# State-space stage of a six-stage network: du*B and the scan taken over both states at once, with four PSUM banks for du*B and du read from SBUF

## The reference, cut to the stage that changes

The network has six blocks (RWKV, cross-attention, mixture of experts, state-space, feature-map attention, quantised FFN), each followed by a residual sum and a layer norm. Only the state-space block changes: four layers of it, on four sequences of 512 tokens, 512 inner channels, 16 states per channel, all float32. Each layer computes

## Time and profile before

| | |
|---|---|
| median of 3 runs | 3507.62 us (3505.36 to 3519.59) |
| span of the profiled execution | 3514.7 us |
| busy over the whole span | TensorE 82%, VectorE 78%, GpSimd 60%, ScalarE 55% |
| first and last scan start at | 1304.0 us and 3092.5 us |
| VectorE's scans in the stage | 1024, of 1182 to 1222 ns |
| GpSimd's idle time before h*C | 165.3 us, ended by the scan in 165.1 of it |

### The profile page before, as it was taken

How to read it: one execution, slowest core, us unless ns; L and a number is a source line. 1 busy time by engine, 2 the same in 40 slices (tenths; PEclk the granted TensorE clock), 3 DMA queues, 4 the chain that set the end, 5 groups by cost and what they waited for, 6 DMA issues and landing times. The chain is left out here.

```text
span 3514.7 us, 49666 instructions
## 1 busy us (share of the span) xinstructions
PE 2880.8 (82%) x18383; PEld 1572.3 (45%) x18386; DVE 2727.0 (78%) x4601; ACT 1948.6 (55%) x3313; POOL 2093.7 (60%) x1175
## 2 busy tenths in 40 slices
PE   8968888666599459999999999999999999658633
PEld 3437787533477323344444444344443444234412
DVE  4566777755311229999999999999999999967598
ACT  2343344533111047678877788778877788425244
POOL 0015565322300308899999999999999999922100
PEclk9877888788699779999999999999999999979856
DMA  1000000000333234445444454444544444420000
GB/s 52 0 1 4 4 4 4 8 22 0 132 131 130 53 106 144 156 153 175 155 154 153 158 172 157 153 154 158 170 159 155 151 158 146 156 75 1 23 4 21
DMA packets 120573, 343.64 MB, mean 98 GB/s; under 512 B 14875, under 2 KB 45554, under 8 KB 119570
## 3 DMA queue, kind: packets, MB, share of 16 engines
q1 hardware_dynamic: 114450, 331.91, 27.9%
q0 software_dynamic: 3072, 6.00, 0.9%
q10 hardware_dynamic: 2816, 2.62, 0.2%
HBM read 328.21 MB, written 14.68 MB: 98 GB/s over the span
## 5 line engine op out<-in xcount | busy, mean ns | idle before, releaser
L2126 POOL TENSOR_TENSOR mb_h<-mb_h,mb_BC 128x1024 f32<-128x1024 f32 x512 | 1216.9, 2398 | 165.3 <-DVE mb_h L2418 165.1
L2418 DVE TENSOR_TENSOR_SCAN mb_h<-mb_dA,mb_bx 128x512 f32<-128x512 f32 x1024 | 1187.8, 1201 | 18.4 <-ACT mb_dA L2281 18.4
L2514 PE MATMUL mb_y<-mb_h,ident 128*128 128x512 f32 x2048 | 951.4, 606 | 115.2 <-POOL mb_h L2126 115.1
L2281 ACT ACTIVATE mb_dA<-mb_delta,mb_A 128x511 f32<-128x511 f32 x1024 | 659.5, 712 | 180.7 <-DVE mb_h L2418 177.3
L2514 PEld LDWEIGHTS mb_y<-mb_h,ident 128*128 128x128 f32 x2048 | 374.2, 191 | 655.1 <-issue 394.4
L2414 DVE TENSOR_TENSOR mb_bx<-mb_du,mb_BC 128x512 f32<-128x512 f32 x1024 | 650.1, 680 | 1.9 <-ACT mb_du L2225 1.9
L250 PE MATMUL mb_p<-mb_xT,mb_in_w 128*128 128x512 f32 x512 | 238.1, 609 | 19.9 <-ACT mb_sz L2185 13.8
L250 PE MATMUL mb_p<-mb_upad,mb_convd 128*128 128x512 f32 x512 | 225.0, 592 | 0.8 <-ACT mb_upad L2173 0.8
L1830 DVE TENSOR_TENSOR me_h<-me_s,me_p 128x320 f32<-128x320 f32 x64 | 31.2, 487 | 219.8 <-ACT me_s L1807 219.8
L756 POOL COPY rs_vs<-rw_v 128x256 f32<-128x256 f32 x16 | 9.4, 585 | 301.3 <-PEq L81 237.5
L1784 POOL DMA_INDIRECT me_y<-expert_results,slot x32 | 30.9, 966 | 257.7 <-DMA expert_results<-me_oe 248.2
(11 more groups left out here) (452 smaller groups left out, 5518.2 us busy)
## 6 DMA issues: line engine op xcount, KB each, us to landing
mb_BC<-mamba_BC SPq DMA_DIRECT2D x256, 1024.0 KB, 5.2
me_W<-in_L_ffn_W SPq DMA_DIRECT2D x24, 1024.0 KB, 9.2
mb_in_w<-in_L_attn_in_proj_w SPq DMA_DIRECT2D x4, 1024.0 KB, 4.9
mb_convd<-in_mamba_taps SPq DMA_DIRECT2D x4, 1024.0 KB, 7.3
expert_rows<-me_zero SPq DMA_DIRECT2D x1, 2560.0 KB, 10.6
x<-in_x SPq DMA_DIRECT2D x4, 512.0 KB, 5.6
me_xe<-expert_rows SPq DMA_DIRECT2D x8, 256.0 KB, 10.6
expert_results<-me_oe ACTq DMA_DIRECT2D x8, 256.0 KB, 7.5
```

The source lines that it names most:

```text
L2126: tt(hk, hk, buffer(k, it)[:, 1, :, :], ALU.mult).then_inc(*pos(f"hc_{k}{part}"))
L2281: i = av(dA[k % 2][:, c, s, 1:], delta[:, it % 2, mc, 1:], ACT.Exp, scale=A[:, MC * layer(it) + mc, n:n + 1])
L2418: nc.vector.tensor_tensor_scan(h[k % NBUF][:, c, s, :], dA[k % 2][:, c, s, :], bx[s][:, :], 0.0, ALU.mult, ALU.add).then_inc(*dvs(f"sc{s}_ ...
L2514: i = mm(ybank[c][:, :], m.ident[:, :], h[k % NBUF][:, c, s, :], start=False, stop=e == HALF - 1 and s == SU - 1)
```

```diff
--- before.py
+++ after.py
@@ -1927,11 +1927,11 @@
         dA = [sb(f"mb_dA{i}", [P, CU, SU, T]) for i in range(2)]
         h = [sb(f"mb_h{i}", [P, CU, SU, T]) for i in range(NBUF)]
         ln = ln_buffers(sb, "mb_ln", TPB)
-        sums, deviations = sb("mb_sums", [P, TPB]), sb("mb_deviations", [P, TPB, D])
+        sums, deviations = sb("mb_sums", [P, TPB]), lnv[:, 0:CU, :].rearrange("p c t -> p (c t)").rearrange("p (q n) -> p q n", q=TPB)
+        late_rate = sb("mb_late_rate", [P, CU, T])
         fln = [ln_buffers(sb, f"mb_fln{i}", 2 * TPB) for i in range(2)]
         ybank = [pb(f"mb_y{i}", [P, 512]) for i in range(CU)]
-        du = [pb(f"mb_du{i}", [P, 512]) for i in range(CU)]
-        bx = [pb(f"mb_bx{i}", [P, T]) for i in range(SU)]
+        bx = [pb(f"mb_bx{i}", [P, SU, T]) for i in range(CU)]
         bank = [pb(f"mb_p{i}", [P, 512]) for i in range(2)]
         CB, DTB = 0, 1
         HALF = UN // 2
@@ -1946,8 +1946,8 @@
         pps = signal("tensor_s", "D0 " + " ".join(f"y{k}" for k in us[:HALF]) + " D1 " + " ".join(f"y{k}" for k in us[HALF:]))
         acf = signal("scalar_f", f"xT {each('u')} {each('v')} pr {each('d')} ze ln mx {each('z')}")
         acs, act_ = signal("scalar_s", per("dA")), signal("scalar_t", "res lnmean lnvar lnsqrt")
-        dvf, dvs = signal("vector_f", "zs"), signal("vector_s", per("bx0", "bx1", "sc0", "sc1"))
-        acd, acy, pog = signal("scalar_d", "sh0 sq0 sh1 sq1 du0a du0b du1a du1b"), signal("scalar_y", "y0 y1"), signal("gate", "gate0 gate1")
+        dvf, dvs = signal("vector_f", "zs"), signal("vector_s", " ".join(f"bx_{k}a bx_{k}b sc_{k}a sc_{k}b" for k in us))
+        acd, acy, pog = signal("scalar_d", "sh0 sq0 sh1 sq1"), signal("scalar_y", "y0 y1"), signal("gate", "gate0 gate1")
         dvt = signal("vector_t", "lnrstd")
         pof, pol, pos, pot = signal("rate", "ll0 pl0 dl0 du0 pl1"), signal("rate_late", "ll1 dl1 du1"), signal("pool_s", per("hc")), signal("affine", "ln0 ln1 lw lb", B)
         dve2, act2 = Steps(sem("mb_vector2"), "res " + LN_VECTOR), Steps(sem("mb_scalar2"), LN_SCALAR)
@@ -2091,7 +2091,9 @@
                 def rate_input(j, half, steps):
                     b = blocks(half)
                     po.wait_ge(*steps.at(f"dl{half}", j))
-                    tt(poly[:, b, :], delta[:, j % 2, b, :], u[:, j % 2, b, :], ALU.mult).then_inc(*steps(f"du{half}"))
+                    if half:
+                        po.wait_ge(*dvs.at(f"bx_{UN - 1}b", j - 1))
+                    tt(late_rate[:, :, :] if half else poly[:, b, :], delta[:, j % 2, b, :], u[:, j % 2, b, :], ALU.mult).then_inc(*steps(f"du{half}"))
 
                 def gate(it, half):
                     po.wait_ge(*acy.at(f"y{half}", it))
@@ -2121,7 +2123,7 @@
                     for k in us:
                         wait_bc(po, k, it)
                         for c, part in enumerate("ab"):
-                            po.wait_ge(*dvs.at(f"sc1_{k}{part}", it))
+                            po.wait_ge(*dvs.at(f"sc_{k}{part}", it))
                             hk = h[k % NBUF][:, c, :, :]
                             tt(hk, hk, buffer(k, it)[:, 1, :, :], ALU.mult).then_inc(*pos(f"hc_{k}{part}"))
                         if k == 0:
@@ -2211,18 +2213,12 @@
 
                 def softplus3(j, half):
                     a.wait_ge(*dvf.at("zs", j))
-                    a.wait_ge(*acd.at("du1b", j - 1))
+                    if half == 0:
+                        a.wait_ge(*dvs.at(f"bx_{HALF - 1}b", j - 1))
                     square = poly[:, blocks(half), :]
                     av(square, z[:, blocks(half), :], ACT.Square, scale=3.0 ** -0.5, bias=shift[:, 1:2]).then_inc(*acd(f"sh{half}"))
                     a.wait_ge(*acd.at(f"sh{half}", j))
                     av(square, square, ACT.Identity, bias=shift[:, 3:4]).then_inc(*acd(f"sq{half}"))
-
-                def inputs(it, half):
-                    kb, tb = before(half * HALF, it, 1)
-                    a.wait_ge(*(pol if half else pof).at(f"du{half}", it))
-                    for c, part in enumerate("ab"):
-                        a.wait_ge(*dvs.at(f"bx1_{kb}{part}", tb))
-                        av(du[c][:, :], poly[:, half * CU + c, :], ACT.Copy).then_inc(*acd(f"du{half}{part}"))
 
                 def copy_y(it, half):
                     a.wait_ge(*pps.at(f"y{HALF * half + HALF - 1}", it))
@@ -2243,6 +2239,8 @@
                     a.wait_ge(*pot.at("ln1", turn - 1))
                     av(ln.mv[:, :, 0], sums[:, :], ACT.Copy, scale=1.0 / D).then_inc(*act_("lnmean"))
                     a.wait_ge(*act_.at("lnmean", turn))
+                    if turn + 2 < TURNS:
+                        a.wait_ge(*pof.at("dl0", turn + 2))
                     for q in range(TPB):
                         i = av(deviations[:, q, :], row(turn, q), ACT.Square, scale=-1.0, bias=ln.mv[:, q, 0:1], accum_out=ln.mv[:, q, 1:2])
                     i.then_inc(*act_("lnvar"))
@@ -2275,13 +2273,11 @@
                             a.wait_ge(*(pol if half else pof).at(f"dl{half}", it))
                         kb, tb = before(k, it, 2)
                         for c, part in enumerate("ab"):
-                            a.wait_ge(*dvs.at(f"sc1_{kb}{part}", tb))
+                            a.wait_ge(*dvs.at(f"sc_{kb}{part}", tb))
                             for s in range(SU):
                                 mc, n = half * CU + c, e * SU + s
                                 i = av(dA[k % 2][:, c, s, 1:], delta[:, it % 2, mc, 1:], ACT.Exp, scale=A[:, MC * layer(it) + mc, n:n + 1])
                             i.then_inc(*acs(f"dA_{k}{part}"))
-                        if k % HALF == 0:
-                            inputs(it, half)
                         if it == 0 and k == 0:
                             for c in ms:
                                 silu_z(0, c)
@@ -2405,18 +2401,20 @@
                         kb, tb = before(k, it, NBUF)
                         v.wait_ge(*pps.at(f"y{kb}", tb))
                         wait_bc(v, k, it)
+                        if k % HALF == 0:
+                            v.wait_ge(*(pol if half else pof).at(f"du{half}", it))
+                        rates = late_rate if half else poly
+                        kp, tp = before(k, it, 1)
                         for c, part in enumerate("ab"):
-                            kp, tp = (k, it) if c else before(k, it, 1)
-                            if k % HALF == 0:
-                                v.wait_ge(*acd.at(f"du{half}{part}", it))
-                            for s in range(SU):
-                                v.wait_ge(*dvs.at(f"sc{s}_{kp}{'ab'[1 - c]}", tp))
-                                tt(bx[s][:, :], du[c][:, :], buffer(k, it)[:, 0, s, :], ALU.mult).then_inc(*dvs(f"bx{s}_{k}{part}"))
+                            v.wait_ge(*dvs.at(f"sc_{kp}{part}", tp))
+                            tt(bx[c][:, :, :], rates[:, c:c + 1, :].broadcast_to([P, SU, T]), buffer(k, it)[:, 0, :, :],
+                               ALU.mult).then_inc(*dvs(f"bx_{k}{part}"))
+                        for c, part in enumerate("ab"):
                             v.wait_ge(*acs.at(f"dA_{k}{part}", it))
-                            for s in range(SU):
-                                v.wait_ge(*dvs.at(f"bx{s}_{k}{part}", it))
-                                nc.vector.tensor_tensor_scan(h[k % NBUF][:, c, s, :], dA[k % 2][:, c, s, :], bx[s][:, :], 0.0,
-                                                             ALU.mult, ALU.add).then_inc(*dvs(f"sc{s}_{k}{part}"))
+                            v.wait_ge(*dvs.at(f"bx_{k}{part}", it))
+                            join = lambda r: r.rearrange("p s t -> p (s t)")
+                            nc.vector.tensor_tensor_scan(join(h[k % NBUF][:, c, :, :]), join(dA[k % 2][:, c, :, :]), join(bx[c][:, :, :]), 0.0,
+                                                         ALU.mult, ALU.add).then_inc(*dvs(f"sc_{k}{part}"))
                         if more and k == 10:
                             clip(j)
                         if it > 1 and k == 2:
```

## The result

| | before | after |
|---|---|---|
| median | 3516.59 us (5 runs, 3505.36 to 3519.85) | 4066.63 us (5 runs, 4057.94 to 4072.40) |
| ratio | 1 | 1.1569, 95% interval 1.1546 to 1.1592 |
| span of the profiled execution | 3514.7 us | 4070.5 us |
| first scan starts, last scan starts | 1304.0, 3092.5 us | 1311.6, 3646.5 us |

What follows compares the result with a forecast made beforehand. VectorE's products and GpSimd's work, unable to overlap, bound the state-space stage: 1,730 + 615 = 2,345 us, 555 us more than now, plus 45 us for poor fit; 3,508 + 600 = about 4,110 us, range 3,980 to 4,270.

Steps and rivals of the forecast that it cites:

- Where the stage stood: State-space stage, scans covering about 1,790 us: VectorE full (397 of 400 us), GpSimd nearly so (387 of 400 us).
- the exclusion: State-space stage: a VectorE product with two SBUF inputs and a GpSimd instruction cannot run together; 555 us more.
- The evidence of one slow instruction: VectorE's L849, two SBUF inputs: 1.59 us, ending 0.28 us after GpSimd's product; its twin 0.41 us with GpSimd done.
- That GpSimd waits in turn: State-space stage: GpSimd was expected to wait for VectorE's two-SBUF-input products too, so both engines' work adds up.
- The sum: State-space stage: GpSimd's 1,730 us and 512 products x 1.2 us = 615 us make 2,345 us, 555 us more.
- instructions that don't fit: State-space steps: two products a step, GpSimd's taking 2.35 us, don't fit between one another; perhaps 45 us added.
- The saving: Joined products and scans: 0.13 us per pair of each, some 70 us of VectorE's time; buys nothing as both engines wait.
- ScalarE's copies and TensorE: State-space stage: ScalarE's copies of du weren't on the path; TensorE less busy, nothing counted for its clock.
- The rivals: Experiments' other explanations: joined 1024-element instructions cost the time, a step's new order and waits do, or the product itself is slow.
- that case, no exclusion: L849's wait was something else or doesn't apply with PSUM output; about 3,455 us; faster was given 0.06.

## Why the prediction was right

The main cause of the 550 us: the product du*B took both inputs from SBUF after the change, and such a VectorE instruction and GpSimd's instructions run only one at a time: each of the 512 products took 1.2 us longer on average (2418 against 1211 ns with one SBUF input), some 615 us in all. The forecast was 4,110 us (3,980 to 4,270), and the kernel took 4066.63 us, against 3516.59 before.

- **Where the stage stood.** It was said that VectorE was full and GpSimd nearly so. That held, and made the exclusion so dear: there was no idle time to put the waits in. The product's mean is about 2418 ns in the changed kernel, and 1211 ns with its first input taken from the PSUM bank that it writes and nothing else of the schedule changed (a minimum stands in for the multiplication, and du isn't read). So each product waits for 1.2 us on average: one of a step's two waits out a whole GpSimd instruction (255 of the 512 took about 3.4 us), the other 0.3 us or less as a rule. 512 x 1.2 us = 615 us of waits, less the 54 us that joined instructions save (6.62 against 6.83 us a step, 256 steps), is 561 us; measured 550.
- **The evidence of one slow instruction.** The forecast rested on a VectorE product in another stage, with both inputs in SBUF, that took 1.59 us beside a GpSimd instruction and whose twin took 0.41 us without one. It carried over to a product that writes to PSUM. With only that first input moved to PSUM the kernel took 3502.83 us; with du still in SBUF and GpSimd's product cut to a column per 512 it took 3439.88 us, with every VectorE product at 1.2 us. The Trainium skill, page "SBUF — State Buffer", section "Who interferes with whom", states that a VectorE instruction with two SBUF inputs contends with a GpSimd instruction that reads SBUF, and that one with at most one SBUF input, outside the 2-port modes, does not. The traces agree: 2418 ns against 1211 ns, and a scan with one such input took 2264 and 2265 ns in these two kernels.
- **That GpSimd waits in turn.** It was expected, and the trace after shows it: GpSimd's product of h with C went from 2398 to 2844 ns. In the kernel with the small GpSimd instruction that instruction took 1.09 us beside a product, and 0.20 us beside a scan, and one of GpSimd's instructions of unchanged size took 3333 instead of 2370 ns.
- **The sum.** GpSimd's time and the products' time laid end to end, 1,730 + 615 us, plus 45 us for instructions that don't fit, made a stage of 2,390 us; it took 2,340 us (1309.3 to 3648.8). Mis-sized was GpSimd's share, read from one stretch of 400 us (0.968). Over 1310 to 3070 us it was busy for 1666.9 of 1760 us, 0.947, which gives 1,695 us; so the sum is 2,310 us, and about 30 us are left for what doesn't fit. The 45 us were an estimate without a working, and that so little is lost was in part luck: with du in SBUF and four products of 512 in a step, about the same work to lay end to end, the stage took 2,770 us (1309.0 to 4078.6).
- **The saving.** It was put at some 70 us of VectorE's time, from 0.13 us for each pair of products and of scans; it is 54 us by the step (0.21 us), and 56 us by the stage in the kernel with the small GpSimd instruction (1735.0 against 1790.9 us). That it "buys nothing" beside the exclusion was only argued, and stays open: no run took it away alone, and the account by VectorE's waits above does subtract it. Cutting the instructions into halves with du in SBUF cost 436 us (4502.48 us), but through more turns taken, not through the lost saving.
- **ScalarE's copies and TensorE.** ScalarE's copies of du were said not to be on the path; the trace before has VectorE waiting for them 1.9 us in the whole run. TensorE's granted clock fell from 1.00 to 0.92 as a mean over 1310 to 3070 us, that is from 2.4 GHz throughout to a part of the time at 1.2 GHz, while it waited for GpSimd more often, and its products of h took 689 instead of 606 ns. This isn't on the path: VectorE has 3.2 us of idle time before its scans and none before its products in the whole stage.

The rivals fell. The joined instructions with du left in PSUM and one pair of banks took 3641.82 us: 131 us slower than before, from the strict alternation of product and scan, while the product stayed at 1232 ns and GpSimd's at 2388 ns. Order, banks and waits of the changed kernel without the second SBUF input gave 3502.83 us. For that case, no exclusion, the forecast had named 3,455 us; it had put nothing for the clip of softplus, one VectorE instruction a turn, which waits for GpSimd too and took 69.0 us in all instead of 22.6.

## What to carry to other kernels

Before an operand of a VectorE instruction is moved from PSUM to SBUF, count its SBUF inputs and look at how busy GpSimd is there: if both inputs come to lie in SBUF and GpSimd is near full, add the two engines' times instead of taking the longer; how the instructions fit comes on top (30 us here, some 460 us with products of half the size). If GpSimd has idle time and asks second, the cost can fall on it alone, as with the small GpSimd instruction. The sign in a trace is an instruction of fixed size with a wide spread of durations on both engines and no recorded idle time; look for one instance beside GpSimd and one without, as both may stand in the kernel before. Fewer instructions save a little each (here 0.1 us for a pair of products and a pair of scans together), and only if the shared buffer doesn't make them wait for each other's end.

## What the runs showed of the hardware that was not expected

- **The clip waited for two GpSimd instructions.** It has one input in SBUF and writes SBUF, and handles 2048 elements in 1.2 us, twice the rate of the product (1024 in 1.2 us). It took 4950 ns as a median in the kernel whose product reads PSUM, and 1425 ns before. It asked at 2260.49 us while one GpSimd instruction ran, and ran only after that one and the next, at about 2264.4 us. The Trainium skill, "SBUF — State Buffer", "Who interferes with whom", counts `tensor_scalar` among the instructions that can enter a 2-port mode and then contend with GpSimd; the 1.2 us for 2048 elements and the stretched records agree with it. In the 13 turns in which it waited for two it had asked about 1.6 us before the first one's end; where it got in after one, in two turns here and in the kernel before, it had asked 0.3 to 0.8 us before that end. Why the second GpSimd instruction goes first in the one case and the clip in the other is open: no run was made for it.
- **The number of turns counts.** With du in SBUF, four products of 512 in a step made the kernel 436 us slower than two of 1024, though their own work is about the same: 437 of the 1024 waited out a whole GpSimd instruction, 1.7 a step, against 255 of 512, one a step.
- **A wait of VectorE for itself costs.** With product and scan alternating on one pair of banks, the time of a part rose from 3.50 to 3.75 us: the records stand about 0.1 us apart, where they overlapped by 0.08 us before.
